# A graph layer in chunks of 1024 edges: another condition for the row gathers, and edge messages made in two halves

## What was changed

Gathers no longer wait for the landing of the previous chunk, and the memset is gone. The gathers of chunk c wait until the edge products of chunk c - 2 are done (before: of chunk c - 7), and this holds from chunk 2 on (before: from chunk 8 on). The addition and the maximum of a chunk are made in two halves of four tiles. TensorE makes the first half of the next chunk's edge products after the first half of the message and the second half after the second, both ahead of the count steps of the chunk.

```diff
-TL = T - 1
+LEAD = 1
...
             def chunk_rows(i, u, paced=True, tiles=T):
                 c = i * IS + u
-                if u:
-                    pool.wait_ge(rows_in[(u - 1) % RS], i * (2 * 16 * TL) + ((u - 1) // RS + 1) * (16 * TL))
                 if paced:
-                    pool.wait_ge(ea_done, c - (RS - 2))
-                    pool.wait_ge(idled, c - 1)
-                elif u > 1:
-                    pool.wait_ge(idled, u - 1)
+                    pool.wait_ge(ea_done, c - LEAD)
                 if u % RS == 0:
                     pool.wait_ge(index_in[u % IS // RS], (i + (u // IS + 1)) * 16)
                 pool.sem_inc(gathers_begun, 1)
-                if u:
-                    nc.gpsimd.memset(idle[:, :], 0.0).then_inc(idled, 1)
-                gather(rows[:, u % RS], table0, index[:, u % IS], rows_in[u % RS], last_in[u % RS], tiles)
-
-            pool.wait_ge(filled, 5)
+                gather(rows[:, u % RS], table0, index[:, u % IS], rows_in[u % RS], tiles)
+
             pool.wait_ge(table_out, 2 * NU * 16)
             for u in range(RS):
-                chunk_rows(0, u, False)
+                chunk_rows(0, u, u > LEAD)
...
                 steps, more_at = steps_of(c)
+                pe.wait_ge(edges_in[v // 2], (i + (1 if v else 2)) * 16)
+                pe.wait_ge(msg_first, c + 1)
+                edge_linear(v, 0).then_inc(ea_first, 1)
+                pe.wait_ge(msg_done, c + 1)
+                edge_linear(v, 1).then_inc(ea_done, 1)
                 pe.wait_ge(row_done, c + 1)
                 count_steps(c, u, 0, *steps[0])
-                pe.wait_ge(msg_done, c + 1)
-                pe.wait_ge(edges_in[v // 2], (i + (1 if v else 2)) * 16)
-                edge_linear(v, 0)
                 count_steps(c, u, 1, *steps[1])
-                edge_linear(v, 1).then_inc(ea_done, 1)
...
             def add_rows(i, u):
-                dve.wait_ge(ea_done, i * IS + (u + 1))
-                into = rows[:, u % RS].rearrange("p (a b) d -> p a b d", b=TH)
-                rounds = i * (IS // RS) + (1 + u // RS)
-                dve.wait_ge(rows_in[u % RS], rounds * (16 * TL))
-                dve.wait_ge(last_in[u % RS], rounds * 16)
-                nc.vector.tensor_tensor(by_bank, by_bank, into, ALU.add).then_inc(add_done, 1)
+                first, second = (rows[:, u % RS, h * TH:(h + 1) * TH, :] for h in range(2))
+                rounds = i * (IS // RS) + (1 + u // RS)
+                dve.wait_ge(ea_first, i * IS + (u + 1))
+                dve.wait_ge(rows_in[u % RS], rounds * (16 * T))
+                nc.vector.tensor_tensor(by_bank[:, 0], by_bank[:, 0], first, ALU.add).then_inc(add_first, 1)
+                dve.wait_ge(sum_done, i * IS + (u + 3))
+                dve.wait_ge(add_first, i * IS + (u + 1))
+                nc.vector.tensor_scalar(msg[:, u % 2, 0:TH, :], by_bank[:, 0], 0.0, None, ALU.max
+                                        ).then_inc(msg_first, 1)
+                dve.wait_ge(ea_done, i * IS + (u + 1))
+                nc.vector.tensor_tensor(by_bank[:, 1], by_bank[:, 1], second, ALU.add).then_inc(add_done, 1)
+                dve.wait_ge(add_done, i * IS + (u + RS + 1))
+                nc.vector.tensor_scalar(msg[:, u % 2, TH:T, :], by_bank[:, 1], 0.0, None, ALU.max
+                                        ).then_inc(msg_done, 1)
...
-            def take_max(i, u):
-                dve.wait_ge(add_done, i * IS + (u + RS + 1))
-                dve.wait_ge(sum_done, i * IS + (u + 3))
-                nc.vector.tensor_scalar(msg[:, u % 2].rearrange("p (a b) d -> p a b d", b=TH), by_bank,
-                                        0.0, None, ALU.max).then_inc(msg_done, 1)
```

More of the change, by code:

```diff
@@ L144, in gnn_kernel @@
         iota_i = sb("iota_i", [P, P], I32)
-        idle = sb("idle", [P, 512])
         iota_d = sb("iota_d", [P, P], I32)
@@ L286, in gnn_kernel @@
         iota_moved = sem("iota_moved")
-        idled = sem("idled")
         index_in = [sem(f"index_in{h}") for h in range(2)]
@@ L291, in gnn_kernel @@
         rows_in = [sem(f"rows_in{u}") for u in range(RS)]
-        last_in = [sem(f"last_in{u}") for u in range(RS)]
         x_index = [sem(f"x_index{h}") for h in range(2)]
         x_rows = [sem(f"x_rows{u}") for u in range(NS)]
+        ea_first = sem("ea_first")
         ea_done = sem("ea_done")
+        add_first = sem("add_first")
         add_done = sem("add_done")
+        msg_first = sem("msg_first")
         msg_done = sem("msg_done")
@@ L507, in _, with gather @@
             nc.gpsimd.memset(zone[D:P, 0:NS * CE], 1.0).then_inc(filled, 1)
-            def gather(into, table, at, signal, last, tiles=T):
+            def gather(into, table, at, signal, tiles=T):
                 for t in range(tiles):
@@ L512, in gather @@
                         out=into[:, t, :], out_offset=None, in_=table,
-                        in_offset=bass.IndirectOffsetOnAxis(ap=at[:, t:t + 1], axis=0)).then_inc(signal if t < TL else last, 16)
+                        in_offset=bass.IndirectOffsetOnAxis(ap=at[:, t:t + 1], axis=0)).then_inc(signal, 16)
             def chunk_rows(i, u, paced=True, tiles=T):
                 c = i * IS + u
-                if u:
-                    pool.wait_ge(rows_in[(u - 1) % RS], i * (2 * 16 * TL) + ((u - 1) // RS + 1) * (16 * TL))
                 if paced:
-                    pool.wait_ge(ea_done, c - (RS - 2))
-                    pool.wait_ge(idled, c - 1)
-                elif u > 1:
-                    pool.wait_ge(idled, u - 1)
+                    pool.wait_ge(ea_done, c - LEAD)
                 if u % RS == 0:
@@ L551, in _ @@
                         pool.sem_inc(gathers_begun, 1)
-                        gather(rows_x[:, u], table1, index[:, u], x_rows[u], x_rows[u])
+                        gather(rows_x[:, u], table1, index[:, u], x_rows[u])
             pool.end_ifs()
@@ L696, in _ @@
             pe.wait_ge(filled, 5)
-            edge_linear(0, 0)
+            edge_linear(0, 0).then_inc(ea_first, 1)
             edge_linear(0, 1).then_inc(ea_done, 1)
@@ L1254, in last_rows @@
                 dve.wait_ge(ea_done, c + 1)
-                dve.wait_ge(rows_in[c % RS], (c // RS) * (16 * TL) + 16 * T_END)
+                dve.wait_ge(rows_in[c % RS], (c // RS) * (16 * T) + 16 * T_END)
                 nc.vector.tensor_tensor(ea, ea, rows[:, c % RS, 0:T_END, :], ALU.add).then_inc(add_done, 1)
@@ L1297, in next_rows @@
                 add_rows(i, u + 1)
-                take_max(i, u + 1)
             def half_turn(i, u0, skip, ends=False):
@@ L1319, in _ @@
             add_rows(0, 0)
-            take_max(0, 0)
             half_turn(0, 0, 1)
```

## The program it belongs to

```python
h = relu(layernorm(x))
ea = edge_attr @ W_edge.T + b_edge
msg = relu(h[src] + ea)
aggr = segment_sum(msg, dst, num_segments=N_NODES)
h = (1.0 + eps) * h + aggr
x = x + (relu(h @ W1.T + b1) @ W2.T + b2)
# second layer: softmax over the incoming edges of each node, of relu(h2)[src]
```

## The kernel as it stood

| | |
|---|---|
| time, median of 3 runs | 2846.48 us (2823.39 to 2846.66) |
| profiled execution, its own time | 2838.78 us |
| its span | 2836.9 us |
| busy share: TensorE matmul, VectorE, ScalarE, GpSimd | 68%, 66%, 27%, 57% |
| mean granted clock of TensorE | 0.829 |
| chain that ended last, by engine | POOL 41%, DMA 22%, issue 19%, PE 15% |

### Its profile

The page is one execution under the profiler, slowest core; times in us unless marked ns, Lnnn a source line. Parts: engine busy times, 40 slices in busy tenths (PEclk is TensorE's granted clock), DMA queues, the critical chain, the costliest instruction groups (busy, mean ns, idle before and its releaser), DMA issues.

```text
span 2836.9 us, 45982 instructions
## 1 busy us (share of the span) xinstructions
PE 1937.6 (68%) x11623; PEld 1616.1 (57%) x11624; DVE 1861.6 (66%) x4248; ACT 763.7 (27%) x1322; POOL 1630.4 (57%) x1773
## 2 busy tenths in 40 slices
PE   4777666566665656666656566566676666999999
PEld 2466555455554545555545455455555555788887
DVE  8998766676676666666666666666776778433333
ACT  4001111122222223333333333343444445100000
POOL 5766767677666666767666676677776771000000
PEclk9898777877777778787777777777878778999999
DMA  4233333333333334343434444444444443756564
GB/s 144 48 93 92 83 83 85 90 94 96 94 98 94 101 87 115 102 113 92 108 104 107 110 112 111 108 114 117 122 116 118 121 124 103 250 206 222 205 216 143
DMA packets 152997, 336.31 MB, mean 119 GB/s; under 512 B 59610, under 2 KB 109786, under 8 KB 137053
## 3 DMA queue, kind: packets, MB, share of 16 engines
q1 hardware_dynamic: 24852, 168.19, 19.4%
q0 software_dynamic: 50016, 76.92, 12.8%
q10 hardware_dynamic: 77990, 89.82, 9.3%
HBM read 244.90 MB, written 89.88 MB: 118 GB/s over the span
## 4 chain that ended last, share of the span: by engine, by line
POOL 41%; DMA 22%; issue 19%; PE 15%; ACT 1%; DVE 1%; POOLq 0%; ACTq 0%; DVEq 0%; SPq 0%
POOL rows_buf L511 37%; DMA rows_buf<-table,index 22%; PE ps L780 13%; POOL idle L528 4%; ACT features_buf L852 1%; PE ps L794 0%; DVE moments L1029 0%; PE ps L764 0%; DMA table<-features_buf 0%; PE ps L788 0%; POOLq L521 0%; ACT zone L942 0%; PE ps L806 0%; PE ps L706 0%; DVE mean_var L1032 0%
## 5 line engine op out<-in xcount | busy, mean ns | idle before, releaser
L511 POOL DMA_INDIRECT rows_buf<-table,index x1563 | 1518.2, 971 | 470.0 <-issue 457.6
L706 PE MATMUL ps<-zone,planes 128*128 128x400 f16 x2352 | 664.6, 401 | 821.9 <-DVE zone L1278 752.4
L706 PEld LDWEIGHTS ps<-zone,planes 128*128 128x128 f16 x2352 | 265.6, 113 | 990.4 <-issue 933.5
L910 ACT ACTIVATE features_buf<-ps 128x800 f16<-128x800 f32 x392 | 328.2, 837 | 1571.0 <-PE ps L706 1565.5
L1278 DVE TENSOR_SCALAR zone<-iota_c,planes 128x400 f16<-128x400 int16 x2352 | 673.0, 339 | 55.6 <-issue 50.3
L596 PEld LDWEIGHTS ps<-wet,zone 128*128 128x128 f32 x3136 | 613.0, 274 | 51.6 <-issue 46.5
L1250 DVE TENSOR_TENSOR ps<-ps,rows_buf 128x768 f32<-128x768 f32 x195 | 188.0, 964 | 610.5 <-DMA rows_buf<-table,index 599.5
L596 PE MATMUL ps<-wet,zone 128*128 128x96 f32 x3136 | 586.0, 352 | 0.0
L583 PE MATMUL ps<-onehot,features_buf 128*96 128x128 f32 x3120 | 422.0, 280 | 0.0
L583 PEld LDWEIGHTS ps<-onehot,features_buf 128*96 128x96 f32 x3120 | 388.5, 171 | 14.1 <-issue 0.9
L1052 DVE TENSOR_TENSOR planes<-ps,planes 128x1536 f16<-128x1536 f32 x196 | 341.4, 1742 | 0.0
(11 more groups left out here) (162 smaller groups left out, 598.0 us busy)
## 6 DMA issues: line engine op xcount, KB each, us to landing
counts<-features_buf ACTq DMA_DIRECT2D x392, 200.0 KB
zone<-edge_t SPq DMA_DIRECT2D x98, 768.0 KB
rows_buf<-counts SPq DMA_DIRECT2D x32, 1600.0 KB, 6.2
planes<-counts SPq DMA_DIRECT2D x17, 1600.0 KB, 6.3
rows_buf<-table,index POOLq DMA_INDIRECT x1563, 5.0
final<-residual ACTq DMA_DIRECT2D x48, 48.0 KB, 3.1
out<-final ACTq DMA_DIRECT2D x48, 48.0 KB, 3.6
zone<-table ACTq DMA_DIRECT2D x46, 48.0 KB, 3.2
```

Of the source, the lines that this page charges most:

```text
L511: nc.gpsimd.indirect_dma_start(out=into[:, t, :], out_offset=None, in_=table, in_offset=bass.IndirectOffsetOnAxis(ap=at[:, t:t + 1], axis= ...
L706: nc.tensor.matmul(count_ps[:, bass.ds(banks[k], WC)], row_hot[:, u % 2, g * GS + k, :], pair_hot[:, g * GS + k, :], start=False, stop=Fal ...
L910: nc.scalar.activation(count_out[:, k], bank, ACT.Copy, accum_out=row_sum[:, bass.ds(p, 1)]).then_inc(moved, 1)
```

## On the chip

New time over old: 0.9215, so faster.

The changed kernel takes 2602.23 us, median of 10 runs (2595.38 to 2609.03), against 2821.59 us for the kernel before in 10 runs beside it: a ratio of 0.9215, 95% interval 0.9181 to 0.9249. The profiled execution has a span of 2599.2 us, the one before 2836.9 us.

The account below looks back on a forecast made before the run. Gather issue on GpSimd was taken to bound the kernel: 255 us less until the last gather gave about 2590 us, and 20 us for slowed gathers and delayed rows made 2610 us, with 8 chances in 10 between 2545 and 2730 us.

Parts of the forecast that it names:

- gathers cost the same without the waits: GpSimd's gathers: each still takes 971 ns busy and 0.30 us of gap, 1.27 us, so eight take 10.2 us.
- The fear that gathers pile up and each takes 1.55 us: GpSimd's queue: gathers not waiting for landings take 1.55 us each, kernel near 3000 us; slower by over 1%: 0.07.
- 255 us go until the last gather: GpSimd's gather loop: the last gather ends near 2100 instead of 2356 us, 255 us less.
- a loss at the start: GpSimd at the start: only two chunks gathered before the first edge products, addition from 113.9 us; not all 340 us return.
- 0.1 us of semaphore work a chunk: GpSimd between chunks: some 0.1 us of semaphore work each, 20 us over the remaining gathers.
- the edge products two chunks back come in time: GpSimd's new gather condition: met in time, as a chunk costs VectorE 8.1 us and TensorE 7.3 us.
- the halves leave VectorE under the gathers' 10.2 us a chunk: VectorE's split addition and maximum: 0.3 to 0.5 us more a chunk on 8.1 us, still under 10.2 us.
- TensorE's 7.3 us of work a chunk leave it room enough: TensorE's loop: a chunk costs it 7.3 us, so edge products should meet the gather condition in time.
- The 20 us added for slower gathers and late rows: Added to the total: 20 us for gathers slowed by denser VectorE work and for rows that edge loads delay.

## Review

### Why the prediction was right, and where it missed

**The main cause.** GpSimd's gather sequence bounded the loop, and two things stood between chunks in it: the wait for the previous chunk's landing, 235.9 us in all, and the memset, 104.1 us. Without them the gathers go on while rows land. With only these two taken out of the kernel before, its seven-chunk condition kept, it took 2512.45 us instead of 2827.65 us, ratio 0.8891: 315 of the 340 us came back. With the new two-chunk condition as well, messages and TensorE's order as before, it took 2555.12 us, ratio 0.8999; with the message halves and the new order alone it took 2854.55 us, ratio 1.0084. So the gain of the change, 0.9215, is all GpSimd's, and the rest of the change gives part of it back. The landing wait carries most of it: with the memset put back the changed kernel still took 2640.69 us, ratio 0.9306. TensorE's clock does not explain the gain: its mean in the profiled executions is 0.859 of full speed with the gather condition alone and 0.879 in the changed kernel, which is slower.

**That gathers cost the same without the waits: right.** 974 ns against 971, and the gap between two stayed 0.30 us. The fear that gathers pile up and each takes 1.55 us did not come true. The Trainium skill, "DMA: Bandwidth & Descriptors", section "Anatomy of one DMA — SWDGE (gpsimd) path", says that a transfer's fixed cost of some 2.0 us is mostly its completion. An estimate by that page for the 49 KB of one gather is 2.0 + 49152/436000 = 2.1 us. In the trace of the kernel before the shortest landing took 2.4 us, which is near it; the median that its page gives is 5.0 us.

**That 255 us go until the last gather, with a loss at the start: right, the exact time in part by luck.** The forecast put it near 2100 us, and it started at 2100.2 us instead of 2354.6 us. Two chunks of lead instead of eight leave GpSimd standing 43.55 us at the start. With the seven-chunk condition put back the changed kernel took 2557.22 us instead of 2602.23 us; with the same in the kernel that has only the gather change, 2512.45 us instead of 2555.12 us. But the forecast let the third chunk's gathers begin with the first addition, at 113.9 us, and they began some 9 us earlier, at 104.45 us, since the first edge products are enough. It also counted 0.1 us of semaphore work a chunk, 20 us, which no run shows: where nothing is waited for, the gap between two chunks is 0.30 us like any other. Some 21 us of waits for edge products near the end, which were forecast as nothing, made up for it. With TensorE's old order put back, the last gather started at 2077.0 us.

**That the edge products two chunks back come in time: right for most of the loop.** From 200 to 1800 us GpSimd's gaps ahead of them are the ordinary 0.30 us. From 1800 us to the end of the gathers they came late by 21 us in all. With TensorE's old order put back, the gaps put to them after 200 us stay at 0.30 us (13.4 us in 44 gaps), so this too is the new order's price.

**That the halves leave VectorE under the gathers' 10.2 us a chunk: right.** They were to cost 0.3 to 0.5 us a chunk; VectorE's busy time rose from 1861.6 to 1887.4 us, 0.13 us a chunk, and its work is still 8.1 us a chunk. Halves without the new order cost 4 us by the medians and 15 us by the ratios, with overlapping intervals.

**That TensorE's 7.3 us of work a chunk leave it room enough: the step that missed.** TensorE was costed by busy time alone. At each chunk's start it loads its registers, 1.6 us that don't count as its work, and the new order puts sixteen edge products right behind that, ahead of the count steps and sums. VectorE then waited 110.6 us for the sums (9.3 us with the old order put back). From 460 to 1440 us the loop kept the gathers' pace, 10.21 us a chunk, but from 1440 us on a chunk took 10.69 us, against 10.17 us with the old order put back. With that old order and all else changed the kernel took 2558.70 us, ratio 0.9052: the order costs 44 us by the medians and 46 us by the ratios. In the profiles 23.2 us of that are a later last gather and 15.8 us work left behind it. That the order costs this is shown; that the register load and the sixteen products in one piece are how, rests on the traces: from 1440 us on the load (1.70 us), the 1.03 us to the first edge product, the sixteen products (2.77 us) and the stretch from the first count step to the last (5.73 us), with some 0.5 us of overlap, are the whole chunk of 10.7 us. That only the last third is hit fits TensorE's wait until ScalarE has cleared the counts' banks in PSUM, 0.7 us from 200 to 1000 us and 30.2 us from 1800 to 2110 us. No run moved the load or changed ScalarE's part, so the share of each stays open.

**The 20 us added for slower gathers and late rows: the right size by luck.** Gathers did not slow. Instead 16.5 us were lost after the last gather, where TensorE and VectorE still had piled-up work: 29.8 us to the step after the loop, against 13.3 us. With TensorE's old order put back it is 14.0 us, so nearly all of this is again the order.

**The total.** 254.4 us at the gathers less 16.5 us behind them are 237.9 us, and the profiled spans differ by 237.7 us. The forecast of 2610 us counted 235 us off a base of 2846 us; the base measured later, in more runs, was 2821.59 us and the gain 219 us. So the closeness of 2610 to 2602.23 us is in part two deviations that cancel.

### What to carry to other kernels

Where one engine issues many small gathers, its own sequence (issue, gap, and every wait between groups) is the loop; wait there for a buffer that must be free, not for the last transfer to land, and allow as many chunks of lead as buffers permit. An engine whose busy share leaves room can still hold others up by the order of its work, and by register loads, which count as no work: look for both before moving work ahead of what other engines wait for. A change of several parts should be timed part by part; here one part gave 10%, and another took 1.6% back.

### What the runs showed of the hardware that was not expected

Gathers get longer under some VectorE work. Timeline of the kernel before while tables are prepared, GpSimd and VectorE:

```profile
39.23 1.82 POOL L511 DMA_INDIRECT rows_buf<-table,index  x1 [0.30 <-issue]
41.35 2.32 POOL L511 DMA_INDIRECT rows_buf<-table,index  x1 [0.30 <-issue]
...
48.02 0.94 POOL L511 DMA_INDIRECT rows_buf<-table,index  x1 [0.30 <-issue]
```

```profile
39.90 1.03 DVE L1145 TENSOR_SCALAR planes<-planes 128x1664 f32<-128x1664 f32 x1
40.96 1.89 DVE L1147 TENSOR_TENSOR planes<-planes 128x1664 f32<-128x1664 int32 x1
42.89 1.89 DVE L1149 SCALAR_TENSOR_TENSOR zone<-planes,zone 128x1664 int32<-128x1664 f32 x1
```

While VectorE works from SBUF to SBUF without a pause, a gather takes 1.82 and 2.32 us; at 48.02 us, with VectorE idle, 0.94 us. The Trainium skill, "SBUF — State Buffer", section "🔬 SBUF: two separate sides", says that GpSimd cannot write its descriptors while a VectorE instruction in a two-port mode holds the port pair that the two share. The trace agrees in kind; it does not show the modes, and which of VectorE's instructions do it was not separated here.

The longest gather of all runs stands in the kernel before without landing wait and memset, its seven-chunk condition kept (timeline of GpSimd and VectorE):

```profile
62.22 9.11 POOL L512 DMA_INDIRECT rows_buf<-table,index  x1 [0.30 <-issue]
```

```profile
60.78 6.10 DVE L1178 TENSOR_SCALAR onehot_x<-onehot,reach 128x392 f16<-128x392 int16 x26 [0.31 <-PE ps L649]
66.80 4.42 DVE L1183 TENSOR_SCALAR onehot_x<-onehot,last_win 128x392 f16<-128x392 int16 x13
```

It ended at 71.33 us, 0.11 us after the last instruction of VectorE's unbroken row (71.22 us). With the seven-chunk condition in the changed kernel a gather of 5.41 us ended 0.12 us after the same row. But in the kernel before five gathers beside the same 26 instructions took 0.94 to 1.00 us, so such work does not always hold a gather up; what decides stays open.

A memset between chunks cost less than its time. Put back in the changed kernel it was busy 106.6 us, but the last gather came only 45.2 us later: gathers and the gaps put to "issue" shrank by 48.4 us (974 to 963 ns a gather, gaps from 462.6 to 432.1 us). Most of the gaps' share can be seen: the gather behind a memset had a gap of some 0.16 us instead of 0.30 us, which over 195 chunks is 27 us. Why the gathers themselves became shorter stays open.
